# Attention 1 with stacked split scores in both orders, a GpSimd triangle and a pipeline by pairs of heads

### Which function is being tuned?

```python
# x: (4, 512, 256), 16 heads of 16
scale = dh ** 0.25
q = proj(Q, Wq, bq) / scale          # Q = layernorm(x)
k = proj(K, Wk, bk) / scale          # K = V = ctx
v = proj(V, Wv, bv)
scores = jnp.einsum('bhqd,bhkd->bhqk', q, k)
scores = jnp.where(j <= i, scores, -jnp.inf)      # causal
attn = jax.nn.softmax(scores, axis=-1)
out = jnp.einsum('bhqk,bhkd->bhqd', attn, v)
out = out.transpose(0, 2, 1, 3).reshape(B, S, D)
return out @ Wo + bo
```

### What was edited?

Only attention 1 is rebuilt; attention 0 and both expert stages compute as before. Queries and keys are split into two fp32r parts, a rounded high part (ScalarE) and the rest (VectorE), written to DRAM and loaded back in stacks: for each head 16 rows of (k high, k low, k high) against (q high, q high, q low), so that one fp32r matmul of 48 rows gives the product. Two heads lie in the two halves of the partitions and form a pair. The scores are computed twice: by rows, only for the maximum, and, five pairs later, transposed (keys by queries), with two more rows that hold ones against minus the maximum in two parts. The exponential of the transposed scores is stored directly as what the values' matmul reads. The diagonal blocks lose their upper triangle by `affine_select` on GpSimd. The maxima come to the rows by a transpose on TensorE and small DMAs. The projections, layernorms, gate and routing are placed as single jobs between the pairs, all through one PSUM bank (`spare`); the biases of values and output are folded into one and added to x by GpSimd, the layernorm's square root is GpSimd's `pow`, and the loops over batches are written out. The last store of x moves ahead of the loads of experts 1. The diff, cut to its core:

```diff
+NPAIR = NH // 2
+PAIRS = NPAIR * B
+LAG = 5
+KROWS = 3 * DH
+POFF = (0, 512, 896, 1152)
...
+            def write_rows(op, b):
+                split, written = ((q_split, q_written), (k_split, k_written))[op]
+                if b:
+                    sp.wait_ge(stack_odd, 192 * b)
+                sp.wait_ge(split, 2 * b + 2)
+                for hl, t in enumerate((shi, slo)):
+                    sp.dma_start(qk_rows[op, hl].rearrange("(c p) k -> p c k", p=P), t[:, :, :].bitcast(F32)).then_inc(written, 16)
...
+            def stack(half):
+                b = half // 2
+                sp.wait_ge(q_written, 32 * b + 32)
+                sp.wait_ge(k_written, 32 * b + 32)
+                if half >= 3:
+                    sp.wait_ge(sT_psum, 6 * (4 * (half - 3) + 4))
+                for dst, op, parts in ((kst, 1, (0, 1, 0)), (qst, 0, (0, 0, 1))):
+                    for row, hl in enumerate(parts):
+                        rows = qk_rows[op, hl, half % 2 * P:(half % 2 + 1) * P, :].rearrange("(r a d) k -> a d r k", a=2, d=DH)
+                        for a in range(2):
+                            at = a * 64 + row * DH
+                            sp.dma_start(dst[at:at + DH, half % 3, :, :].bitcast(F32), rows[a]).then_inc((stack_even, stack_odd)[half % 2], 16)
...
+            def stack_maxima(half):
+                sp.wait_ge(nm_taken, half + 1)
+                for hl in range(2):
+                    for a in range(2):
+                        at, src = a * 64 + KROWS + hl, (hl * 2 + a) * 16
+                        sp.dma_start(qst[at:at + 1, half % 3, :, :].rearrange("p r (t q) -> p (r t) q", t=TB).bitcast(F32),
+                                     nmT[half % 2][src:src + 16, :].bitcast(F32)).then_inc((nm_even, nm_odd)[half % 2], 16)
...
-                        pe.matmul(bank[part][:, at:at + w], qT1[:, c, q * P:(q + 1) * P], kz[:, h, 0:w], start=True, stop=False)
-                        last = pe.matmul(bank[part][:, at + q * P:at + w], ident_b[:, :], causal_b[:, :], start=False, stop=True)
...
-                            src = p1[:, h % 2, QOFF[q] + k * P:QOFF[q] + (k + 1) * P]
-                            last = pe.transpose(bank[3 + min(k, 2)][:, at + (q - k) * P:at + (q - k + 1) * P], src, ident)
...
+                def scores(n, part):
+                    half, r = n // 4, n % 4
+                    if n % 4 == 0 and part == 0:
+                        pe.wait_ge((stack_even, stack_odd)[half % 2], 192 * (half // 2 + 1))
+                    k = 3 * n + part
+                    if k >= 2:
+                        pe.wait_ge(s_taken, k - 1)
+                    unit = spair[k % 2]
+                    tiles = ((3, 0),) if part == 0 else ((2, 0),) if part == 1 else ((1, 0), (0, 256))
+                    for q, at in tiles:
+                        for a in range(2):
+                            rows = slice(a * 64, a * 64 + KROWS)
+                            pe.matmul(unit[:, a, at:at + (q + 1) * P], qst[rows, half % 3, r, q * P:(q + 1) * P],
+                                      kst[rows, half % 3, r, 0:(q + 1) * P], start=(at == 0), stop=False)
+                    for q, at in tiles:
+                        for a in range(2):
+                            last = pe.matmul(unit[:, a, at + q * P:at + (q + 1) * P], ident_b[:, :], causal_b[:, :], start=False,
+                                             stop=(q == tiles[-1][0]))
+                    last.then_inc(s_psum, 1)
+                def scores_turned(m, part):
+                    half, r = m // 4, m % 4
+                    if m % 4 == 0 and part == 0:
+                        pe.wait_ge((nm_even, nm_odd)[half % 2], 64 * (half // 2 + 1))
+                        pe.wait_ge(ones_in, 64)
+                    for a in range(2):
+                        e = 2 * (3 * m + part) + a
+                        if e >= 2:
+                            pe.wait_ge(probs1, e - 1)
+                        rows = slice(a * 64, a * 64 + KROWS + 2)
+                        for k, at in ((part, 0),) if part < 2 else ((2, 0), (3, 256)):
+                            last = pe.matmul(sT[a][:, at:at + S - k * P], kst[rows, half % 3, r, k * P:(k + 1) * P],
+                                             qst[rows, half % 3, r, k * P:S], start=True, stop=True)
+                        last.then_inc(sT_psum, 1)
+                def values(j):
+                    pe.wait_ge(masked, j + 1)
+                    pe.wait_ge(v1_ready, 2 * (j // 4) + 2)
+                    if j:
+                        pe.wait_ge(o_taken, j)
+                    for k in range(TB):
+                        for i in range(HG):
+                            last = pe.matmul(oacc[32 * i:32 * i + 32, k * P:S], v1[:, k, j % 4 * HG + i, :],
+                                             pT[:, j % 2, i, POFF[k]:POFF[k] + S - k * P], start=(k == 0), stop=(k == TB - 1))
+                    last.then_inc(o_psum, 1)
...
+                for n in range(PAIRS + 2 * NPAIR - 2):
+                    s, b, m = n % NPAIR, n // NPAIR, n - LAG
+                    for part in range(3):
+                        if n < PAIRS:
+                            scores(n, part)
+                        if 0 <= m < PAIRS:
+                            scores_turned(m, part)
+                        if part == 0 and s in (0, 4) and 4 <= n <= PAIRS:
+                            turn_maxima(n // 4 - 1)
+                        if part == (1 if s in (0, 4) else 0) and n % 2 == 0 and 8 <= n <= PAIRS + 6:
+                            turn_out(n // 2 - 4)
...
+                    if n % 2 and 7 <= n <= PAIRS + 5:
+                        values((n - 7) // 2)
...
+                def exps(m, part):
+                    j = m // 2
+                    if m % 2 == 0 and part == 0 and j >= 2:
+                        act.wait_ge(o_psum, j - 1)
+                    w = (512, 384, 384)[part]
+                    for a in range(2):
+                        act.wait_ge(sT_psum, 2 * (3 * m + part) + a + 1)
+                        act.activation(pT[:, j % 2, m % 2 * 2 + a, POFF[part]:POFF[part] + w], sT[a][:, 0:w], ACT.Exp).then_inc(probs1, 1)
...
+                def high(b, c, psum, bias, other, value, signal):
+                    if value:
+                        act.wait_ge(other, value)
+                    act.wait_ge(psum, 2 * b + c + 1)
+                    act.activation(shi[:, c, :], spare[:, :], ACT.Identity, bias=bias[:, c:c + 1]).then_inc(signal, 1)
...
+                def take_out(j):
+                    act.wait_ge(o_psum, j + 1)
+                    if j:
+                        act.wait_ge(ot_psum, j)
+                    act.activation(oTs[:, :], oacc[:, :], ACT.Copy).then_inc(o_taken, 1)
...
+                def mask(j):
+                    pool.wait_ge(probs1, 12 * j + 12)
+                    for k in range(TB):
+                        block = pT[:, j % 2, :, POFF[k]:POFF[k] + P]
+                        last = pool.affine_select(block, block, [[0, HG], [1, P]], ALU.is_ge, 0.0, base=0, channel_multiplier=-1)
+                    last.then_inc(masked, 1)
...
+                def maxima(n, part):
+                    k = 3 * n + part
+                    half, r = n // 4, n % 4
+                    dve.wait_ge(s_psum, k + 1)
+                    for q, at in ((3, 0),) if part == 0 else ((2, 0),) if part == 1 else ((1, 0), (0, 256)):
+                        last = dve.tensor_reduce(nm[:, half % 2, :, r, q], spair[k % 2][:, :, at:at + (q + 1) * P], AX.X, ALU.max, negate=True)
+                    last.then_inc(s_taken, 1)
+                def split_maxima(half):
+                    dve.wait_ge(s_taken, 12 * half + 12)
+                    if half:
+                        dve.wait_ge(nm_psum, half)
+                    parts = nmx[:, 0:64].rearrange("p (v n) -> p v n", v=2)
+                    flat = nm[:, half % 2, :, :, :].rearrange("p a r t -> p (a r t)")
+                    chn.link(dve.tensor_copy(parts[:, 0, :], flat))
+                    dve.tensor_tensor(parts[:, 1, :], flat, parts[:, 0, :].bitcast(F32), ALU.subtract).then_inc(nm_ready, 1)
...
+                def low(b, c, high, bias, signal):
+                    dve.wait_ge(high, 2 * b + c + 1)
+                    dve.scalar_tensor_tensor(slo[:, c, :], spare[:, :], bias[:, c:c + 1], shi[:, c, :].bitcast(F32), ALU.add,
+                                             ALU.subtract).then_inc(signal, 1)
...
```

More of the change, by code:

```diff
@@ L96, in sem @@
             return ctx.enter_context(nc.semaphore(name))
-        bank = [ctx.enter_context(nc.psum_tensor(f"bank{i}", [P, 512], F32)) for i in range(8)]
+        with ExitStack() as scope:
+            bank = [scope.enter_context(nc.psum_tensor(f"bank{i}", [P, 512], F32)) for i in range(8)]
+        with ExitStack() as scope:
+            spair = [scope.enter_context(nc.psum_tensor(f"spair{i}", [P, 2, 512], F32)) for i in range(2)]
+            sT = [scope.enter_context(nc.psum_tensor(f"sT{i}", [P, 512], F32)) for i in range(2)]
```

(195 more changed lines are left out.)

529 lines of the change are left out of this document (257 added, 272 removed).

### What does the profiler show before the change?

How to read it: one execution, slowest core, us unless ns; L and a number is a source line. 1 busy time by engine, 2 the same in 40 slices (tenths; PEclk the granted TensorE clock), 3 DMA queues, 4 the chain that set the end, 5 groups by cost and what they waited for, 6 DMA issues and landing times.

```text
span 1244.6 us, 24669 instructions
## 1 busy us (share of the span) xinstructions
PE 1058.4 (85%) x7470; PEld 883.2 (71%) x7470; DVE 885.5 (71%) x2173; ACT 692.1 (56%) x1314; POOL 268.6 (22%) x200
## 2 busy tenths in 40 slices
PE   4959419999958998998998993379999999999995
PEld 2545318999825665665666662279999999999995
DVE  2373739999856757657656755278889889889883
ACT  0525218888716645654664651256766767667672
POOL 0013041323300002101200301203334333233333
PEclk9866659999979999999999996589999999999998
DMA  6001077777440001001100101758787788888873
GB/s 211 25 14 57 4 232 220 239 233 228 146 177 1 1 13 53 23 1 45 42 0 17 53 1 46 243 178 236 222 244 227 226 241 235 233 224 228 242 195 69
DMA packets 122607, 165.63 MB, mean 133 GB/s; under 512 B 14593, under 2 KB 96642, under 8 KB 122562
## 3 DMA queue, kind: packets, MB, share of 16 engines
q1 hardware_dynamic: 102930, 134.25, 34.9%
q0 software_dynamic: 16128, 26.03, 8.8%
q10 hardware_dynamic: 3504, 4.80, 1.1%
HBM read 130.72 MB, written 34.32 MB: 133 GB/s over the span
## 4 chain that ended last, share of the span: by engine, by line
PE 63%; DVE 14%; issue 9%; DMA 7%; ACT 3%; POOL 3%; DVEq 1%; SPq 1%; POOLq 0%; ACTq 0%
PE bank L596 15%; PE bank L583 15%; PE bank L660 10%; PE bank L675 5%; PE bank L685 3%; DMA token_y<-ysb,desti 3%; POOL sorted_x L991 2%; DVE wup L1254 2%; PE bank L523 2%; PE bank L465 2%; PE bank L627 1%; PE bank L569 1%; DVE wdn L1260 1%; PE bank L726 1%; PE bank L504 1%
## 5 line engine op out<-in xcount | busy, mean ns | idle before, releaser
L583 PE MATMUL bank<-xT,wup 128*128 128x256 f32 x2232 | 282.7, 287 | 8.0 <-DVE xT L1265 8.0
L596 PE MATMUL bank<-wdn,hid 128*128 128x256 f32 x2232 | 283.3, 286 | 0.8 <-issue 0.8
L583 PEld LDWEIGHTS bank<-xT,wup 128*128 128x128 f32 x2232 | 277.1, 196 | 9.3 <-DVE xT L1265 4.0
L596 PEld LDWEIGHTS bank<-wdn,hid 128*128 128x128 f32 x2232 | 273.0, 193 | 1.1 <-issue 1.1
L1008 POOL DMA_INDIRECT out<-ysb,desti x70 | 140.9, 2012 | 310.5 <-ACT ysb L857 271.7
L991 POOL DMA_INDIRECT sorted_x<-xn,sloti x80 | 77.7, 972 | 536.0 <-DVE sloti L1129 513.4
L660 PE MATMUL bank<-regA,qT 128*128 128x512 f32 (+3 forms) x512 | 179.3, 473 | 8.1 <-ACT p L925 4.2
L842 ACT ACTIVATE hraw<-bank,bup 128x256 f32<-128x256 f32 x280 | 117.0, 474 | 117.7 <-PE bank L583 117.6
L1394 DVE TENSOR_REDUCE negmax<-bank 128x1 f32<-128x512 f32 (+3 forms) x256 | 117.3, 487 | 76.9 <-PE bank L661 73.7
L925 ACT ACTIVATE p<-bank,negmax 128x512 f32<-128x512 f32 (+3 forms) x256 | 120.5, 525 | 84.2 <-DVE negmax L1394 83.8
L1272 DVE TENSOR_TENSOR hid<-hraw,hid 128x512 fp32r<-128x512 f32 x186 | 128.8, 693 | 6.4
(11 more groups left out here) (186 smaller groups left out, 1172.6 us busy)
## 6 DMA issues: line engine op xcount, KB each, us to landing
wraw_up<-in_up SPq DMA_DIRECT2D x35, 1024.0 KB, 5.0
wraw_down<-in_L_ffn_Wdown SPq DMA_DIRECT2D x35, 1024.0 KB, 5.6
xsc<-sorted_x SPq DMA_DIRECT2D x58, 264.0 KB, 2.9
wraw_up<-in_up SPq DMA_DIRECT2D x23, 512.0 KB, 4.1
wraw_down<-in_dn SPq DMA_DIRECT2D x23, 512.0 KB, 4.4
bdn<-in_L_ffn_bdown SPq DMA_DIRECT2D x35, 128.0 KB, 4.7
ctxT<-in_ctxT SPq DMA_DIRECT2D x8, 512.0 KB, 4.4
gat<-token_y SPq DMA_DIRECT2D x4, 1024.0 KB, 9.6
```

Of the source, the lines that this page charges most:

```text
L583: last = pe.matmul(bank[1 + ch][:, m * BT:(m + 1) * BT], wup[par][:, w, c * L["H"] + h * P:c * L["H"] + (h + 1) * P], xT[par][:, v, c * BT ...
L596: last = pe.matmul(bank[5 + par][:, t * D:(t + 1) * D], hid[par][:, v, h * BT + t * P:h * BT + (t + 1) * P], wdn[par][:, w, h * D:(h + 1) ...
```

### What were the times without the change?

| | |
|---|---|
| median of 3 runs | 1244.38 us (1243.78 to 1245.0) |
| profiled execution, its own time | 1246.43 us |
| span of the profiled execution | 1244.6 us |
| granted TensorE clock, mean | 0.918 |
| PE busy | 1058.4 us (85%) |
| PE weight loads busy | 883.2 us (71%) |
| DVE busy | 885.5 us (71%) |
| ACT busy | 692.1 us (56%) |
| POOL busy | 268.6 us (22%) |
| chain that ended last | PE 63%, DVE 14%, issue 9%, DMA 7% |

### What was predicted before the run?

TensorE was taken to bound attention 1: its 195 us plus about 10 us for DRAM, 20 for the ramp and 30 for hand-offs make 255 us, 120 less than 375, so 1124 us, range 1085 to 1172.

### Faster or slower?

Faster: a run takes 3.9% less time than it did.

| | before | after |
|---|---|---|
| median | 1244.08 us (1242.24 to 1245.0, 4 runs) | 1195.97 us (1191.14 to 1198.52, 4 runs) |
| ratio to before | 1 | 0.9611 (95% interval 0.9594 to 0.9629) |
| profiled execution, its own time | 1246.43 us | 1196.79 us |
| its span | 1244.6 us | 1195.0 us |
| granted TensorE clock, mean | 0.918 | 0.859 |

A forecast was written before the change was run, and what follows sets the result against it.

The forecast's parts named there:

- TensorE's time in the stage: Attention 1: TensorE, taken to bound the stage, falls by about 180 us to some 195 us.
- TensorE's sum: Attention 1: without probability transposes and fp32 scores, with new scores added, TensorE's work falls about 180 us to some 195.
- What was taken away: Attention 1 on TensorE: transposes of probabilities, 82 us, and fp32 scores, 179 us for 64 heads of 1280 columns.
- The new scores: Attention 1 on TensorE: scores by rows and transposed, 64 x 2560 columns at 0.5 ns per column, 81 us.
- The rest: Attention 1 on TensorE: work besides scores and probability transposes, with no change in its time forecast.
- The clock: Attention 1: full clock assumed; if gaps drop it to 1.2 GHz, TensorE takes 390 us, program 1320; chance of slower 0.05.
- The start: Before attention 1's first scores: the trip of queries and keys through DRAM costs about 10 us.
- Idle time: Attention 1: five pairs with half the pipeline running, about 20 us, and hand-offs of three engines, about 30 us.
- VectorE: Attention 1: about 230 us falls to 160 to 190 us, almost as long as TensorE.
- The end of the stage: Attention 1's end, the routing of the last batch: a chain at a clock of 0.71 that stays as it is.
- the wrong base: Attention 1: the 375 us from first maximum to last projection, from which TensorE's fall of about 180 us was taken.

### Why was the prediction wrong in size?

The forecast was 120 us faster, and 48 us were measured. The direction and what bounds the stage were right. The step that failed is TensorE's time in the stage: forecast at 195 us, it was busy for 275 us, 44 us more by the clock and 36 us more by the sum itself.

**The main cause of the outcome.** Attention 1 is held by TensorE, and the change takes its fp32 score matmuls and the transposes of probabilities away: the scores, their mask and the transposes took 246 us of TensorE before and 121 us after, although the scores are now computed twice. With nothing changed in the old kernel but the type of the score operands (fp32r in place of fp32, low parts left out), it took 1191.7 us (a single run) against 1244.71 us, so the cheaper score matmul alone, at less precision, is worth what the whole rebuild brought. Against that kernel the rebuild saves the transposes (81 us there) and 27 us of the scores by rows, 9 us of idle time and 7 us behind the stage, and gives all of it back: a second set of scores (53 us), a mask dearer by 7 us, 39 us more for values, projections and the rest, and a start 29 us later. Part of that is more time at half clock, 112 us against 55 us. That TensorE still holds most of the rebuilt stage was shown by making its transposed score matmuls twice: 19 us more of busy TensorE, 15 us more of stage, 16 to 18 us more of program.

**TensorE's sum, forecast 180 us less, 195 us in all, was 231 us at full clock.** Three terms were off.

- What was taken away was read too high: 179 us for the fp32 scores was a busy figure in which the tail of one matmul lies under the next group; given to one matmul at a time they took 159 us, and the transposes 73, not 82 us. That is 29 us too much. The other way, the sum was taken from the stage's 375 us and not from the 353 us in which TensorE was busy, 22 us too much to start from.
- The new scores were priced at 0.5 ns per column, 81 us, from the experts' long runs of matmuls. At full clock they took 87 us (94 us as they ran), near the forecast, but for another reason: two heads side by side in the array take the time per column down, and groups of two to four matmuls between hand-offs put it back. When the transposed scores were made twice, the second set cost 0.09 us per matmul (0.29 ns per column) where the first cost about 0.2. The price of short groups shows in the old order too: its fp32r scores over 128 rows took 0.84 ns per column. The mask, left out of the sum, rose from 14 to 27 us (25 us at full clock).
- The rest, 107 us before, was taken as unchanged. At full-clock prices it is 120 us after. The first batch's projection of the values is now in it (16 matmuls of 0.24 us), which lay ahead of the first maximum before, and single jobs between the groups cost more: a transpose of the outputs 0.15 us where it was 0.11 us.

**The clock was taken as full; it was half for 112 of 310 us, 44 us of TensorE's time.** The forecast named this only as the way to a slower program, with the whole stage at half clock. What came is the middle: the clock drops to its lower level (1.2 of 2.4 GHz) and comes back all along the stage, with TensorE busy 89% of it (275 of 310 us). Of its 13 falls in the stage, nine came after 10 us in which TensorE had stood idle for 1.2 to 3.7 us, four after 10 us with 0.4 us of idle time or less. So gaps between the groups, which the forecast named, go before most falls and not before all.

Keeping TensorE busy before the first scores with 17 to 20 us of fp32 matmuls did not help (1198.69 us): the clock was 0.91 and fell to 0.52 when the pairs began. Small 128-row fillers between the groups cut the half clock to 63 us and paid for their own 29 us (1197.94 us); the same fillers with 48 rows left 101 us of it and cost 9.5 us (1205.47 us). In the traced runs TensorE was busy for 91% of the stage with either filler, so its busy share does not account for the difference. The number of rows at work bears on the clock here, and the split scores work 48 and 50 of 128 rows, in short groups. How much of the low clock the rows account for stays rough: over four runs each the mean clock of the program was 0.859 to 0.865 without fillers, 0.862 to 0.870 with thin and 0.869 to 0.881 with dense ones.

The Trainium skill, page "TensorE: Matmul & The Clock Gate", section "A second HAM failure mode: psum-queue depth-cycling", describes a clock that swings between its two levels because of short idle times between groups of matmuls. The swing agrees with this trace (1.00 from 530 to 540 us with TensorE idle for 1.9 us of it, 0.52 in the next 10 us); the two filler runs, whose fillers differ in their rows alone, add that the rows count too.

**The start, forecast 10 us later, was 26 us later.** Queries and keys of the first batch go to DRAM and come back: the split is done at 382 us, the write lands at 386 us, the twelve loads of the first stacks are issued one after another until 392 us and have landed at 400 us; from 390 to 400 us no engine has anything to do. That is 18 us. Ahead of it, the first batch's projections go one by one through the one shared bank: the last ended at 380.5 us, where it had ended at 370.2 us, a cost that the forecast did not have. When the first batch did not wait for its queries (its keys stood in for them), the first maximum came 11 us earlier and the program took 1186.26 us, 8 to 10 us less: most of the term reaches the program's end.

**Idle time, forecast 50 us for the ramp of five pairs and the hand-offs, was 35 us** (25.6 us before). That term was too large; the hand-offs show up inside the groups' prices instead, as above.

**VectorE, forecast at 160 to 190 us, was busy 163 us.** That is within the forecast, and it did not hold the stage: work added to TensorE alone made it longer.

**The end of the stage was to stay as it was.** From the last projection to the end of the program it won 7 us (491 to 484 us). The last store of x, 6.9 us long, was a link of the chain into experts 1 before, and is issued at 712 us now. In the old kernel with fp32r scores, where the store stands in its old place, that part still took 491 us.

In sum: 16 us from the start, 45 us from the score, mask and transpose prices (29 us for what was taken away, 10 for the mask, 6 for the new scores), 13 us from the rest and 44 us from the clock, less 22 us for the wrong base, 15 us of idle time and 7 us at the end, make 74 us. Less 4 us, since the stage was 379 us long before and not 375 (750 us was where its last projection began), that is the 70 us between the measured span and the forecast one.

What is not settled: how the 44 us divide between thin rows and short groups, and what the rebuild would take at full clock throughout; no run held it there (the dense fillers left 63 us). The old order with fp32r scores was run once.

### What carries over to other kernels?

Before a large rebuild, try the one cheap change that it contains: here the type of the score operands in the old order, at less precision, was worth as much as the new order. Price a matmul that is to stand in short groups between hand-offs by what such groups cost, not by a long run's time per column, and take the time of a line with overlaps removed. Work that is moved to fewer rows of the array may be paid in clock: look at the granted clock stretch by stretch, not at TensorE's busy share, which was 89% here while a third of the stage ran at half clock.

### What did the runs show of the hardware?

- Fillers of equal columns, count and place kept the clock up when they used 128 rows (63 us at half clock in the stage) and hardly when they used 48 (101 us, against 107 to 112 us in four traces without any).
- After 17 us of dense fp32 matmuls at a clock of 0.91, the next 20 us, with TensorE busy 15.2 of them on thin score matmuls and small groups, were granted 0.52.
- Two 48-row matmuls of 384 columns in the two halves of the rows were done together 0.45 us after the first began. The Trainium skill, page "TensorE: Matmul & The Clock Gate", section "Part 3: Packing small matmuls — row/col tiling", says that matmuls in different row groups run at the same time. The 0.09 us for each added 50-row matmul of 320 columns on average (0.29 ns per column, against 0.5 for the experts' 128-row ones) agrees with it.
